# Output projection and last down projection on 14 tiles of 128 tokens instead of 16 tiles of 112

## The chip, the cores and the metric

The kernel runs on one core of a Trainium2 chip. The metric is the device time of one execution in microseconds (us); before the change it is 2908.32 us, the median of 3 runs (2905.5 to 2910.08). The engines are TensorE (PE: matmuls, with its weight loads shown apart as PEld), VectorE (DVE), ScalarE (ACT), GpSimd (POOL), and SyncE (SP), which issues most DMAs.

## The reference, cut to what matters

Two gated blocks run one after the other over x of shape 8 x 224 x 512, that is 1792 tokens of 512 features. The change touches the last step of the second cross attention and the last step of the second feed-forward block:

```python
# second cross attention, after softmax(q k) v; out: (8, 224, 1024)
out = jnp.einsum('bnf,fd->bnd', out, Wout)              # (8, 224, 512)
mu = jnp.mean(out, axis=-1, keepdims=True)
var = jnp.var(out, axis=-1, keepdims=True)
out = (out - mu) * jax.lax.rsqrt(var + EPS) * ln_scale + ln_bias
x = x + jnp.tanh(g_xattn[1]) * out
# second feed-forward on y = _layernorm(x)
gate = silu(...); up = ...                              # (8, 224, 1536), quantised
o = act_qdq(gate * up)                                  # one scale over the whole tensor
x = x + jnp.tanh(g_ffn[1]) * (o @ lpbq_dequant(w_down).T)
```

`act_qdq` rounds to 16-bit steps of one scale, taken from the largest absolute value of its whole argument.

## The kernel before, in words

Seven stages run one after the other, with a barrier of all engines between them (`Mem.__exit__`). The constants are `P` = 128 (partitions), `T` = 1792 tokens, `TT` = 112 tokens in a tile, `NT` = 4 tiles in a chunk, `CH` = 448 tokens in a chunk, `NC` = 4 chunks. Every float32 product is made of three matmuls of a high and a low part (`three`, lines 117 to 121: high by high L119, high by low L120, low by high L121; which operand is called low differs, the weights of the array come first). Names in the trace have their stage prefix cut: `p_` stands here for `p5_`, `all_` for tensors that live over all stages.

**The output projection** (`phase_attention_out`, stage p5) runs one turn per tile of 112 tokens, 16 turns, all written out in a row. The attention result lies in HBM transposed (`aT`: 1024 features by 1792 tokens). In a turn:

- SP loads a tile of `aT` (`p_aland`, 8 x 128 partitions of 112 tokens, L1464) and rows of x (`p_xt`, L1468), and stores new rows of x (L1487).
- ACT makes the high part (`p_ah`, L1535) and DVE the low part (`p_al`, L1574) of the tile two turns ahead. This pair is called the split.
- PE makes 8 x 3 = 24 matmuls with the tile as the stationary operand (128 x 112) and `Wout` as the moving one (512 columns), so that a tile's tokens lie on the partitions of the result. Then it transposes the normalised rows of the tile three turns back (4 transposes, L1632).
- DVE takes mean and variance of the result (L1590, L1594). POOL turns them into scale and bias (L1502, L1504, L1506), ACT applies them (`p_z`, L1550), POOL multiplies by the learned scale (L1525) and adds the learned bias to the next tile's x (L1512). DVE adds both (L1607), takes the statistics of the sum (L1609, L1611), POOL turns those into scale and bias again (L1502 to L1506, tile two turns back), ACT makes the normalised row (`p_y`, L1564), DVE takes its largest absolute value (L1600), PE transposes it, and ACT copies it out of PSUM (`all_y_all`, L1555).

**The projections up** (`phase_project`, stage p6a) work on chunks of 448 tokens as moving operand with stationary weights of 128 x 128, 12 matmuls for a chunk, after which ACT reads the result (L1737). The change leaves them as they are.

**The mixing and the last down projection** (`phase_mix_down`, stage p6b) first form gate times up over all tokens and its scale. Then they run tile by tile: ACT scales and rounds a tile of all 12 blocks of 128 features (`p6b_ow`, L1962) and makes its high part (`p6b_ohi`, L1966), DVE the low part (`p6b_olo`, L1992), PE makes 12 x 3 = 36 matmuls (stationary 128 x 112, moving 512 columns), DVE multiplies by the scale and adds x (`p6b_xt`, L1999), and SP stores the rows (L1922) and loads x for the tile four later (L1925). High and low part have two buffers, the PSUM results and `p6b_xt` four. The 16 tiles are 4 turns of a hardware loop (`Fori`) over chunks on PE and ACT, and 3 turns and a written-out rest on DVE.

Every engine works through its own list in program order and waits on semaphores; nothing reorders the work. The order around the change is the one that the code is written in.

## Time and profile before

| | |
|---|---|
| median of 3 runs | 2908.32 us (2905.5 to 2910.08) |
| span of the profiled execution | 2905.0 us |
| PE, PEld busy | 2621.9 us (90%), 2398.0 us (83%) |
| DVE, ACT, POOL busy | 1729.1 us (60%), 1331.3 us (46%), 526.1 us (18%) |
| DMA | 245.25 MB, mean 84 GB/s |
| mean granted TensorE clock | 0.953 |

The page gives no time of the profiled execution beside its span; the span lies 3.3 us below the median of the timed runs and 0.5 us below the fastest. In the order of time the output projection takes the stretch from 2292 to 2411 us, the projections up 2412 to 2675 us, the mixing 2675 to 2765 us and the down projection 2765 us to the end. A busy time counts overlapping matmuls once; the distance from the start of one matmul to the start of the next is what a matmul costs, and it is read from two starts and the number of matmuls between them.

### The profile page before, as it was taken

The page shows a single profiled execution, that of the slowest core. Times are in us where ns is not written, and L with a number is a line of the kernel's source. Part 1 is how long each engine was busy: PE and PEld are TensorE (multiplying, and loading weights), DVE is VectorE, ACT ScalarE, POOL GpSimd, SP SyncE. Part 2 cuts the span into 40 slices and gives each one's busy share as a digit, 9 for nine tenths or more (in the row PEclk, how much of TensorE's full clock was granted, in tenths as well). Part 3 has the DMA queues.
Part 4 walks back from the last instruction along what each step waited for, and adds up shares of the span by engine and source line. Part 5 has one row for each costly group of instructions (what it writes and reads, how often), then busy time and mean ns, then how long its engine had stood idle before and what let it go on. Part 6 is the DMA issues. An engine that isn't in the chain of part 4 may idle for free. (4 is left out here: it accounts for less than half of the span.)

```text
span 2905.0 us, 46824 instructions
## 1 busy us (share of the span) xinstructions
PE 2621.9 (90%) x16422; PEld 2398.0 (83%) x16422; DVE 1729.1 (60%) x2721; ACT 1331.3 (46%) x2306; POOL 526.1 (18%) x787
## 2 busy tenths in 40 slices
PE   4859999698999999999999999999999696997099
PEld 3548888588999999999999999999999576987067
DVE  7765566435666675666666666766665473266822
ACT  3321111224555565555555555655554344376632
POOL 3211011000111111111111111211111291011600
PEclk9979999899999999999999999999999698999599
DMA  5252222344222223222232222222221341022211
GB/s 132 76 184 68 68 91 80 101 147 126 80 76 75 81 76 107 74 77 79 72 109 74 74 75 81 76 82 71 80 73 35 105 127 35 25 93 99 103 45 44
DMA packets 176796, 245.25 MB, mean 84 GB/s; under 512 B 27339, under 2 KB 142027, under 8 KB 176660
## 3 DMA queue, kind: packets, MB, share of 16 engines
q1 hardware_dynamic: 175508, 236.15, 27.7%
q10 hardware_dynamic: 1152, 7.34, 0.6%
q8 instruction: 79, 1.29, 0.2%
q14 instruction: 57, 0.47, 0.1%
HBM read 197.30 MB, written 46.14 MB: 84 GB/s over the span
## 5 line engine op out<-in xcount | busy, mean ns | idle before, releaser
L119 PE MATMUL psum<-p_wh,p_ch 128*125 128x256 f32 x1536 | 443.1, 288 | 0.9 <-DVE p_kt L1273 0.9
L120 PE MATMUL psum<-p_wl,p_ch 128*125 128x256 f32 x1536 | 432.0, 281 | 0.0
L121 PE MATMUL psum<-p_wh,p_cl 128*125 128x256 f32 x1536 | 432.0, 281 | 0.0
L119 PE MATMUL psum<-p_ch,p_wh 128*128 128x374 f32 (+1 forms) x1024 | 344.2, 336 | 11.4 <-DVE p_cl L1264 11.4
L121 PE MATMUL psum<-p_ch,p_wl 128*128 128x374 f32 (+1 forms) x1024 | 343.9, 336 | 0.0
L120 PE MATMUL psum<-p_cl,p_wh 128*128 128x374 f32 (+1 forms) x1024 | 342.5, 335 | 0.0
L1220 ACT ACTIVATE p_p<-psum,p_negm 112x751 f32<-112x751 f32 x256 | 224.9, 884 | 256.4 <-DVE p_negm L1292 256.4
L1273 DVE TENSOR_TENSOR p_kt<-psum,p_kt 64x376 fp32r<-64x376 f32 (+1 forms) x256 | 140.0, 547 | 260.0 <-ACT p_kt L1203 258.1
L1163 POOL TENSOR_TENSOR p_hold<-p_rinv 112x1 f32<-112x1 f32 x256 | 49.5, 193 | 1342.8 <-DVE p_rinv L1299 1342.7
L119 PEld LDWEIGHTS psum<-p_wh,p_ch 128*125 128x125 f32 x1536 | 285.7, 186 | 1.1 <-DVE p_kt L1273 1.1
L120 PEld LDWEIGHTS psum<-p_wl,p_ch 128*125 128x125 f32 x1536 | 286.2, 186 | 0.0
L121 PEld LDWEIGHTS psum<-p_wh,p_cl 128*125 128x125 f32 x1536 | 285.6, 186 | 0.0
L1264 DVE TENSOR_TENSOR p_cl<-kv_land,p_ch 128x752 fp32r<-128x752 f32 x256 | 236.9, 938 | 14.3 <-ACT p_ch L1192 9.4
L1304 DVE TENSOR_TENSOR p_pl<-psum,p_ph 125x448 fp32r<-125x448 f32 (+1 forms) x384 | 227.5, 620 | 19.6 <-ACT p_ph L1228 16.3
L1164 POOL TENSOR_SCALAR p_p<-p_p,p_rinv 112x751 f32<-112x751 f32 x256 | 234.8, 917 | 0.0
L1292 DVE TENSOR_REDUCE p_negm<-psum 112x1 f32<-112x751 f32 x256 | 227.7, 929 | 9.2 <-PE psum L1387 6.6
L1203 ACT ACTIVATE p_kt<-psum 64x376 fp32r<-64x376 f32 (+1 forms) x256 | 122.6, 479 | 231.5 <-PE psum L121 230.0
L1192 ACT ACTIVATE p_ch<-kv_land 128x752 fp32r<-128x752 f32 x256 | 208.2, 830 | 3.1 <-DMA kv_land<-in_ctx_t 2.9
L1400 PE MATMUL psum<-all_ident,p_p 112*125 112x112 f32 (+1 forms) x1536 | 204.5, 270 | 4.6 <-POOL p_p L1164 4.5
L119 PEld LDWEIGHTS psum<-p_ch,p_wh 128*128 128x128 f32 x1024 | 193.0, 188 | 11.7 <-issue 11.7
L1228 ACT ACTIVATE p_ph<-psum 125x448 fp32r<-125x448 f32 (+1 forms) x384 | 195.7, 544 | 15.1 <-PE psum L1400 6.0
L120 PEld LDWEIGHTS psum<-p_cl,p_wh 128*128 128x128 f32 x1024 | 193.0, 188 | 0.0
(254 smaller groups left out, 6014.8 us busy)
## 6 DMA issues: line engine op xcount, KB each, us to landing
kv_land<-in_ctx_t SPq DMA_DIRECT2D x256, 376.0 KB, 3.3
p_q<-scratch_qT SPq DMA_DIRECT2D x64, 224.0 KB, 3.7
p_wq<-in_w_q SPq DMA_DIRECT2D x24, 384.0 KB, 3.6
scratch_wdq<-p_wt SPq DMA_DIRECT2D x24, 384.0 KB, 2.6
p_xt<-scratch_x SPq DMA_DIRECT2D x10, 896.0 KB, 6.6
kv_wland<-in_wkv SPq DMA_DIRECT2D x8, 1024.0 KB, 10.5
p_ctxn<-in_ctx SPq DMA_DIRECT2D x8, 896.0 KB, 8.4
scratch_x<-p_xt SPq DMA_DIRECT2D x8, 896.0 KB, 4.8
```

What stands on the lines that cost most here:

```text
L119: nc.tensor.matmul(out, a_hi, b_hi, start=first, stop=False)
L120: nc.tensor.matmul(out, a_hi, b_lo, start=False, stop=False)
L121: return nc.tensor.matmul(out, a_lo, b_hi, start=False, stop=last)
L1164: nc.gpsimd.tensor_scalar(p[:, n % 4, 0:MK], p[:, n % 4, 0:MK], rinv[:, n % 4:n % 4 + 1], 1.0, ALU.mult, ALU.mult).then_inc(norm_done, 1)
L1192: nc.scalar.activation(ch[:, j // 4, 2 * (j % 4):2 * (j % 4) + 2, :], land[:, j % 4], ACT.Copy).then_inc(c_hi, 1)
L1220: nc.scalar.activation(p[:, n % 4, 0:MK], psum[0:TT, 2 * i:2 * i + 2, :].rearrange("p a n -> p (a n)")[:, 0:MK], ACT.Exp, bias=negm[:, n % ...
L1228: nc.scalar.activation(ph[0:rows, (3 * h + c) % 4, :], psum[0:rows, 4 + c % 2, 0:2 * S], ACT.Copy).then_inc(at_hi, 1)
L1264: v.tensor_tensor(cl[at], land[:, j % 4], f(ch[at]), ALU.subtract).then_inc(c_lo, 1)
L1273: ins = v.tensor_tensor(kt_[DH:P, 1 - par, 2 * j + e, t0:t1], bank[DH * e:DH * (e + 1), 0:t1 - t0], f(kt_[0:DH, 1 - par, 2 * j + e, t0:t1] ...
L1292: v.tensor_reduce(negm[:, n % 4:n % 4 + 1], psum[0:TT, 2 * i:2 * i + 2, :].rearrange("p a n -> p (a n)")[:, 0:MK], AX.X, ALU.max, negate=T ...
L1304: v.tensor_tensor(pl[0:rows, (3 * h + c) % 4, :], psum[0:rows, 4 + c % 2, 0:2 * S], f(ph[0:rows, (3 * h + c) % 4, :]), ALU.subtract).then_ ...
L1400: ins = nc.tensor.transpose(psum[0:rows, 4 + c % 2, at:at + TT], p[:, (2 * h + i) % 4, r0:r0 + rows], ident[0:TT, 0:TT])
```

## The change

Both stages work on 14 tiles of 128 tokens (`NP = T // P`). In the output projection every tile, statistic and buffer gets 128 rows or columns where it had 112; the order of the operations in a turn, the depths of the buffers and the waits stay. In the down projection the hardware loops are gone: 14 tiles are written out on every engine, the helper increments that made the first waits of the loops pass are gone with them, and `x` keeps four buffers (`RX = 4`).

```diff
+NP = T // P
 def phase_attention_out(nc, psum, ident, tg, ymax, y_all, d):
-    NE = NC * NT
+    NE = NP
...
-        aland = m.sb("aland", [P, RA, KI, TT])
-        ah, al = m.sb("ah", [P, RA, KI, TT], F32R), m.sb("al", [P, RA, KI, TT], F32R)
-        scale_b, bias_b = m.sb("scale_b", [TT, D]), m.sb("bias_b", [TT, D])
-        xt = m.sb("xt", [TT, RX, D])
+        aland = m.sb("aland", [P, RA, KI, P])
+        ah, al = m.sb("ah", [P, RA, KI, P], F32R), m.sb("al", [P, RA, KI, P], F32R)
+        scale_b, bias_b = m.sb("scale_b", [P, D]), m.sb("bias_b", [P, D])
+        xt = m.sb("xt", [P, RX, D])
...
-                    sp.dma_start(aland[:, e % RA], d["aT"][:, TT * e:TT * (e + 1)].rearrange("(k p) t -> p k t", p=P)
+                    sp.dma_start(aland[:, e % RA], d["aT"][:, P * e:P * (e + 1)].rearrange("(k p) t -> p k t", p=P)
...
-                        nc.scalar.activation(y_all[:, :, TT * k:TT * (k + 1)],
-                                             psum[:, 4 + k % 2, 0:KD * TT].rearrange("p (k t) -> p k t", k=KD),
+                        nc.scalar.activation(y_all[:, :, P * k:P * (k + 1)],
+                                             psum[:, 4 + k % 2, 0:KD * P].rearrange("p (k t) -> p k t", k=KD),
...
-                            ins = three(nc, psum[0:TT, e % 4, :], ah[:, e % RA, kt, :], al[:, e % RA, kt, :],
+                            ins = three(nc, psum[0:P, e % 4, :], ah[:, e % RA, kt, :], al[:, e % RA, kt, :],
...
-                            ins = nc.tensor.transpose(psum[:, 4 + k % 2, TT * kt:TT * (kt + 1)],
-                                                      y[:, k % 2, P * kt:P * (kt + 1)], ident[0:TT, 0:TT])
+                            ins = nc.tensor.transpose(psum[:, 4 + k % 2, P * kt:P * (kt + 1)],
+                                                      y[:, k % 2, P * kt:P * (kt + 1)], ident[:, :])
...
 def phase_mix_down(nc, psum, g_, u, tg, d, umax, g2max):
-        ow = m.sb("ow", [P, NI1, TT])
-        ohi, olo = m.sb("ohi", [P, 2, NI1, TT], F32R), m.sb("olo", [P, 2, NI1, TT], F32R)
-        xt = m.sb("xt", [TT, NT, D])
+        RX = 4
+        ow = m.sb("ow", [P, NI1, P])
+        ohi, olo = m.sb("ohi", [P, 2, NI1, P], F32R), m.sb("olo", [P, 2, NI1, P], F32R)
+        xt = m.sb("xt", [P, RX, D])
...
-                with act.Fori(0, NC) as c:
-                    for n in range(NT):
-                        act.wait_ge(o_lo, c * NT + n + 1)
-                        hold(act, act_held)
-                        nc.scalar.activation(ow[:, :, :], g_[:, :, bass.ds(c * CH + n * TT, TT)], ACT.Copy,
+                for e in range(NP):
+                    if e:
+                        act.wait_ge(o_lo, e)
+                    nc.scalar.activation(ow[:, :, :], g_[:, :, P * e:P * (e + 1)], ACT.Copy,
...
-                with pe.Fori(0, NC) as c:
-                    for n in range(NT):
-                        pe.wait_ge(o_lo, c * NT + (n + 1 + 1))
-                        pe.wait_ge(x_new, c * NT + n + 1)
-                        for kt in range(NI1):
-                            ins = three(nc, psum[0:TT, n, :], ohi[:, n % 2, kt, :], olo[:, n % 2, kt, :],
-                                        wh[:, kt, :], wl[:, kt, :], kt == 0, kt == NI1 - 1)
-                        ins.then_inc(out_ready, 1)
+                for e in range(NP):
+                    pe.wait_ge(o_lo, e + 1)
+                    if e >= RX:
+                        pe.wait_ge(x_new, e - RX + 1)
+                    for kt in range(NI1):
+                        ins = three(nc, psum[:, e % RX, :], ohi[:, e % 2, kt, :], olo[:, e % 2, kt, :],
+                                    wh[:, kt, :], wl[:, kt, :], kt == 0, kt == NI1 - 1)
+                    ins.then_inc(out_ready, 1)
```

VectorE, output projection, the end of the last two turns that still split a tile; before (the lines are those of the kernel before):

```order
1211 L1590 BN_STATS p_st<-psum 112x6
1212 L1594 BN_AGGR p_mv<-p_st 112x2
1213 L1574 TENSOR_TENSOR p_al<-p_aland,p_ah 128x896
1214 L1600 TENSOR_REDUCE all_ymax<-p_y 112x1
1215 L1607 TENSOR_TENSOR p_xt<-p_xt,p_z 112x512
1216 L1609 BN_STATS p_st<-p_xt 112x6
1217 L1611 BN_AGGR p_mv<-p_st 112x2
```

The same turn of the changed kernel, where every line number of this stage is higher by one:

```order
1197 L1591 BN_STATS p_st<-psum 128x6
1198 L1595 BN_AGGR p_mv<-p_st 128x2
1199 L1575 TENSOR_TENSOR p_al<-p_aland,p_ah 128x1024
1200 L1601 TENSOR_REDUCE all_ymax<-p_y 128x1
1201 L1608 TENSOR_TENSOR p_xt<-p_xt,p_z 128x512
1202 L1610 BN_STATS p_st<-p_xt 128x6
1203 L1612 BN_AGGR p_mv<-p_st 128x2
```

The order is the same. Only the low part of the split has more elements in a partition (1024 instead of 896); the other operations have more partitions and as many elements in each.

VectorE, the beginning of the down projection before, with the hardware loop that starts at its second row:

```order
1372 L1992 SCALAR_TENSOR_TENSOR p6b_olo<-p6b_ow,p6b_ohi 128x1344
1373 L2003 UNCONDITIONAL_BRANCH
1374 L2003 ISA
1375 L1992 SCALAR_TENSOR_TENSOR p6b_olo<-p6b_ow,p6b_ohi 128x1344
1376 L1997 REGISTER_ALU
1377 L1998 ISA
1378 L1999 SCALAR_TENSOR_TENSOR p6b_xt<-psum,p6b_tgo,p6b_xt 112x512
```

And in the changed kernel (`x2` is two instructions in a row):

```order
1358 L1988 SCALAR_TENSOR_TENSOR p6b_olo<-p6b_ow,p6b_ohi 128x1536 x2
1359 L1996 SCALAR_TENSOR_TENSOR p6b_xt<-psum,p6b_tgo,p6b_xt 128x512
1360 L1988 SCALAR_TENSOR_TENSOR p6b_olo<-p6b_ow,p6b_ohi 128x1536
1361 L1996 SCALAR_TENSOR_TENSOR p6b_xt<-psum,p6b_tgo,p6b_xt 128x512
1362 L1988 SCALAR_TENSOR_TENSOR p6b_olo<-p6b_ow,p6b_ohi 128x1536
```

The branches and register instructions are gone, the alternation of low part and closing operation stays. On TensorE the loop of 4 x 36 matmuls becomes 14 x 36 = 504 matmuls in a row.

## Rows read from the trace of the kernel before

**Rows 1.** Busy time by stretch: output projection, down projection (columns: stretch, its length, busy and count by engine)

```profile
2302.00:2412.00 110.00, 101.36 (x448) 74.52 (x448) 71.31 (x117) 47.57 (x67) 86.38 (x128) 0.93 0.48 131
2765.00:2902.00 137.00, 135.53 (x576) 101.62 (x576) 35.57 (x32) 41.20 (x30) 0.00 (x0) 0.99 0.15 46
```

**Rows 2.** Chain that ended last, start of the down projection (start us, us, what)

```profile
2760.82 1.42 ACT p6b_ow L1962
2762.26 1.33 ACT p6b_ohi L1966
2763.62 1.57 DVE p6b_olo L1992
2765.31 0.76 PE psum L119
```

**Rows 3.** Timeline of VectorE, first and last closing operation of 16

```profile
2775.59 0.75 DVE L1999 SCALAR_TENSOR_TENSOR p6b_xt<-psum,p6b_tgo,p6b_xt 112x512 f32<-112x512 f32 x1 [5.86 <-PE psum L121]
...
2900.88 0.75 DVE L1999 SCALAR_TENSOR_TENSOR p6b_xt<-psum,p6b_tgo,p6b_xt 112x512 f32<-112x512 f32 x1 [7.61 <-PE psum L121]
```

**Rows 4.** Groups by line and shape: weight loads of 128 and of 112 columns

```profile
L119 PEld LDWEIGHTS psum<-p6a_yh,p6a_wh 128*128 128x128 f32 x384 | 73.2, 191 | 26.9 <-issue 15.4 <-ACT all_y_all L1737 4.4
...
L119 PEld LDWEIGHTS psum<-p6b_wh,p6b_ohi 128*112 128x112 f32 x192 | 33.7, 176 | 105.2 <-issue 94.5
```

**Rows 5.** Timeline of ScalarE in the projections up, two chunks in a row

```profile
2668.88 0.63 ACT L1737 ACTIVATE all_y_all<-psum,p6a_sy 128x448 f32<-128x448 f32 x1 [1.84 <-PE psum L121]
...
2671.36 0.63 ACT L1737 ACTIVATE all_y_all<-psum,p6a_sy 128x448 f32<-128x448 f32 x1 [1.84 <-PE psum L121]
```

**Rows 6.** Timeline of VectorE, statistics of the results, nine turns apart

```profile
2339.55 0.70 DVE L1590 BATCH_NORM_STATS2 p_st<-psum 112x6 f32<-112x512 f32 x1 [1.53 <-PE psum L121]
...
2394.03 0.70 DVE L1590 BATCH_NORM_STATS2 p_st<-psum 112x6 f32<-112x512 f32 x1 [1.53 <-PE psum L121]
```

**Rows 7.** Timeline: normalised row on ScalarE, its transposes on TensorE

```profile
2338.51 0.82 ACT L1564 ACTIVATE p_y<-p_xt,p_rs 112x512 f32<-112x512 f32 x1
...
2339.38 0.60 PE L1632 MATMUL psum<-all_ident,p_y 112*128 112x112 f32 x4
```

**Rows 8.** Timeline of VectorE (two splits) and GpSimd (one turn)

```profile
2316.92 1.06 DVE L1574 TENSOR_TENSOR p_al<-p_aland,p_ah 128x896 fp32r<-128x896 f32 x1
...
2340.38 1.55 DVE L1574 TENSOR_TENSOR p_al<-p_aland,p_ah 128x896 fp32r<-128x896 f32 x1
...
2339.69 1.30 POOL L1512 TENSOR_TENSOR p_xt<-p_xt,p_bias_b 112x512 f32<-112x512 f32 x1
2341.07 0.91 POOL L1502 TENSOR_SCALAR p_rs<-p_mv 112x1 f32<-112x1 f32 x1
...
2343.34 0.19 POOL L1502 TENSOR_SCALAR p_rs<-p_mv 112x1 f32<-112x1 f32 x1
...
2345.74 1.30 POOL L1512 TENSOR_TENSOR p_xt<-p_xt,p_bias_b 112x512 f32<-112x512 f32 x1
```

**Rows 9.** Timeline, start of the output projection: ScalarE, TensorE, third tile, second result

```profile
2299.79 0.93 ACT L1535 ACTIVATE p_ah<-p_aland 128x896 fp32r<-128x896 f32 x1
...
2301.99 0.77 PE L119 MATMUL psum<-p_wh,p_ah 128*112 128x512 f32 x1 [14.20 <-DVE p_al L1574]
...
2312.13 0.95 ACT L1535 ACTIVATE p_ah<-p_aland 128x896 fp32r<-128x896 f32 x1 [7.04 <-DMA p_aland<-scratch_aT]
...
2316.09 0.70 DVE L1590 BATCH_NORM_STATS2 p_st<-psum 112x6 f32<-112x512 f32 x1 [1.88 <-PE psum L121]
```

**Rows 10.** DMA issues of the output projection (count, KB each, median us to landing)

```profile
p_aland<-scratch_aT SPq DMA_DIRECT2D x16, 448.0 KB, 4.4
```

**Rows 11.** Timeline, last operation of the output projection

```profile
2410.79 0.54 ACT L1555 ACTIVATE all_y_all<-psum 128x448 f32<-128x448 f32 x1 [1.10 <-PE psum L1632]
```

**Rows 12.** Timeline of TensorE, the matmul at which the clock doubled, in both stages

```profile
2307.67 0.49 PE L120 MATMUL psum<-p_wl,p_ah 128*112 128x512 f32 x1
...
2768.43 0.51 PE L120 MATMUL psum<-p6b_wl,p6b_ohi 128*112 128x512 f32 x1
```

More of the change, by code:

```diff
@@ L1589, in _ @@
                         dve.wait_ge(out_ready, e + 1)
-                        own.step(v.bn_stats(st1[:, e % 2, :], psum[0:TT, e % 4, :]))
+                        own.step(v.bn_stats(st1[:, e % 2, :], psum[0:P, e % 4, :]))
                         own.wait()
@@ L1889, in phase_mix_down @@
             s("scales"), s("g_scaled"), s("u_scaled"), s("u_whole"), s("mixed"), s("o_max"), s("tgo_ready"))
[L1890 removed]
+        x_in, x_out = [s(f"x_in{i}") for i in range(RX)], [s(f"x_out{i}") for i in range(RX)]
         o_scaled, o_hi, o_lo, out_ready, x_new = s("o_scaled"), s("o_hi"), s("o_lo"), s("out_ready"), s("x_new")
[L1892 removed]
         u_pool, u_vector, _ = overall_scale(nc, m, "um", umax[:, :], su[:, :], iu[:, :])
@@ L1908, in _, with rows @@
             def _(sp):
-                def rows(name, c, n):
-                    return d[name][CH * c + TT * n:CH * c + TT * (n + 1), :]
+                def rows(name, e):
+                    return d[name][P * e:P * (e + 1), :]
                 for j in range(WS):
                     sp.dma_start(part(wraw, j), d["wdq"][2 * KD + j]).then_inc(w_in[j], 16)
-                for n in range(NT):
-                    sp.dma_start(xt[:, n, :], rows("x3", 0, n)).then_inc(x_in[n], 16)
+                for e in range(RX):
+                    sp.dma_start(xt[:, e, :], rows("x3", e)).then_inc(x_in[e], 16)
                 for j in range(RU, NI1):
@@ L1918, in _ @@
                     sp.dma_start(u[:, j % RU, :], d["upT"][P * order[j]:P * (order[j] + 1), :]).then_inc(u_in[j % RU], 16)
-                for c in range(NC):
-                    for n in range(NT):
-                        sp.wait_ge(x_new, NT * c + n + 1 + NT)
-                        sp.dma_start(rows("out", c, n), xt[:, n, :]).then_inc(x_out[n], 16)
-                        sp.wait_ge(x_out[n], 16 * (c + 1))
-                        if c + 1 < NC:
-                            sp.dma_start(xt[:, n, :], rows("x3", c + 1, n)).then_inc(x_in[n], 16)
+                for e in range(NP):
+                    sp.wait_ge(x_new, e + 1)
+                    sp.dma_start(rows("out", e), xt[:, e % RX, :]).then_inc(x_out[e % RX], 16)
+                    sp.wait_ge(x_out[e % RX], 16 * (e // RX + 1))
+                    if e + RX < NP:
+                        sp.dma_start(xt[:, e % RX, :], rows("x3", e + RX)).then_inc(x_in[e % RX], 16)
             @block.gpsimd
@@ L1954, in _ @@
                         nc.scalar.activation(part(wh, j - 3), part(wraw, j - 3), ACT.Copy).then_inc(w_hi, 1)
[L1955 to L1956 removed]
                 act.wait_ge(o_steps, 5)
[L1958 to L1966 removed]
+                for e in range(NP):
+                    if e:
+                        act.wait_ge(o_lo, e)
+                    nc.scalar.activation(ow[:, :, :], g_[:, :, P * e:P * (e + 1)], ACT.Copy,
+                                         bias=MAGIC, scale=io[:, :]).then_inc(o_scaled, 1)
+                    act.wait_ge(o_scaled, e + 1)
+                    if e >= 2:
+                        act.wait_ge(out_ready, e - 1)
+                    nc.scalar.activation(ohi[:, e % 2], ow[:, :, :], ACT.Copy, bias=-MAGIC).then_inc(o_hi, 1)
             @block.vector
```

64 lines of the change are left out of this document (25 added, 39 removed).

## The prediction

> **What bounds the kernel now.** I read the busy times of the two stretches first, then the chain that ended last, then the timelines of the two stages engine by engine. The reader is to see in the first view that both stages lie on TensorE: it is busy 101.4 of 110 us and 135.5 of 137 us, at a granted clock of 0.93 and 0.99, that is nearly all the time at 2.4 GHz [rows 1]. The chain shows that nothing but TensorE's matmuls stands between the first low part of the down projection and its last closing operation [rows 2, 3].
>
> The down projection is the simple stage. The closing operations of 16 tiles start at 2775.59 to 2900.88 us [rows 3]: 15 turns in 125.29 us, 8.353 us a tile, and with 36 matmuls a tile 232.0 ns a matmul. DVE sits idle 5 to 8 us before each of them, released by the matmuls [rows 3], so ACT, DVE and the DMAs have room.
>
> The output projection looks the same and is not quite. A turn lasts (2394.03 - 2339.55) / 9 = 6.053 us [rows 6], 24 matmuls and four transposes. But the normalised row that is transposed is finished on ACT at 2338.51 + 0.82 = 2339.33 us and the transposes begin at 2339.38 us [rows 7], in every turn: TensorE finishes its matmuls just as the row arrives. The row hangs on GpSimd, which is never idle in a turn: from one bias addition to the next it is 2345.74 - 2339.69 = 6.05 us, without a gap that the timeline marks [rows 8]. One of its small operations takes 0.91 us where its twin in the same turn takes 0.19 us, and it ends (2341.98 us) just when DVE's split ends (2340.38 + 1.55 = 2341.93 us). The split takes 1.55 us there and 1.06 us with GpSimd idle; for its first 0.6 us the bias addition still ran (until 2340.99 us) [rows 8]. So the two engines block each other, and this stage has two bounds that lie within some hundredths of a microsecond: TensorE, and a circle of DVE and GpSimd.
>
> **The change part by part.** The sum is made against the profiled execution, whose span is 2905.0 us; the median of the runs shown is 3.3 us more, and the savings are taken from that median.
>
> *Two tiles fewer in the down projection.* A matmul's price here is set by the 512 moving columns, and these stay; the stationary operand grows from 112 to 128 columns. If the step stays 232.0 ns, 14 tiles save 2 x 8.353 = 16.7 us. What does 128 stationary columns cost? The trace has them with 448 moving columns: a chunk of 12 matmuls takes 2671.36 - 2668.88 = 2.48 us, 206.7 ns a matmul [rows 5]. At 2.4 GHz, 448 columns take 186.7 ns, so 20.0 ns come on top; with 512 columns and 112 wide weights 213.3 of 232.0 ns are columns and 18.7 ns come on top. I take the difference, 1.3 ns: 504 x 1.3 ns = +0.7 us. The ends are 0 (the longer weight load, 191 against 176 ns [rows 4], lies under a running matmul in both) and 206.7 x 512 / 448 - 232.0 = 4.2 ns (the whole step grows with columns), +2.1 us.
>
> *Start and end of the down projection.* Before the first matmul stand scaling, high part and low part of the first tile: 1.42 + 1.33 + 1.57 = 4.32 us [rows 2], each with 12 x 128 elements for 12 x 112. One seventh more is +0.6 us, on the path. For later tiles the same three take some 4.9 us and have a turn of 8.4 us: hidden. The last closing operation has as many elements in a partition as before (0.75 us); its store moves 256 KB for 224 KB, +0.1 us with its share of the tail. The stage: -16.7 + 0.7 + 0.6 + 0.1 = -15.3 us.
>
> *The loops written out.* Branches and register work go from all engines. TensorE shows no wait at them now (the turn is 8.35 us on average, 36 even steps), so I give it 0; the cost of fetching more instructions is a rival below.
>
> *Two turns fewer in the output projection.* 2 x 6.053 = -12.1 us. Of the 14 turns left, 11 have transposes beside them (the first three have none). In each, DVE's split has 1024 elements for 896: 1.06 x 8 / 7 = 1.21 us, +0.15 us. As GpSimd's next small operation waits for the end of the split, and GpSimd has no idle time, its whole circle gets longer by that: 6.20 us a turn, 11 x 0.15 = +1.65 us. Queued behind that operation are the scale and bias of this tile and of the one two turns back, behind these ACT's normalised row, and for this TensorE waits before its transposes. GpSimd's and DVE's other operations keep their length, since only their partitions grow. Ends: 0, when TensorE and not the circle had been the bound; and 0.30 us a turn, 3.3 us, when the start of the split also moves against the bias addition by as much again. The 3 turns without transposes and the 1.3 ns a matmul: +0.1 us.
>
> The Trainium skill has a rule for this ("SBUF — State Buffer", section "SBUF: two separate sides"): DVE and GpSimd share a pair of ports, an operation of DVE with two inputs from SBUF and one of GpSimd exclude each other, and the loser waits for the whole instruction. The trace agrees (0.91 against 0.19 us). By this rule a longer split costs its whole 0.15 us a turn, and the time comes out at 2883.5 us; by a shared bandwidth, which would let both run, it would be nearer 0, and the time 2881.9 us.
>
> *Start of the output projection.* TensorE waits 14.2 us for the first tile's low part [rows 9], after weights and tile have been loaded. The tile's load has 512 KB for 448 KB; at 448 KB in 4.4 us [rows 10] 64 KB more are +0.6 us if all of it shows and 0 if it lies behind the weights; I take 0.3. High and low part of the tile, 0.93 and 1.06 us, get +0.13 and +0.15. Together +0.6 us. The third tile is late already: ACT waits 7.0 us for its load until 2312.13 us, its low part is ready some 2.1 us later, and TensorE needs it about when DVE takes up the second result (2316.09 us) [rows 9], 1.8 us of room. A seventh more in five loads ahead of it eats most of that; I count nothing and keep 1 us for the range.
>
> Another rule of the skill bears on this load ("DMA: Bandwidth & Descriptors", section "Specifications"): a DMA reaches its rate only from pieces of 512 B on. The pieces of `aT` grow from 448 to 512 B, and by the rule the loads get faster, not slower; the sum would then lose the 0.3 us and a little more, 2883 us. No row of this trace separates size and number of pieces.
>
> *End of the output projection.* After the last result, statistics, transposes and copies of three tiles run one after the other until 2411.3 us [rows 11]. Their GpSimd and most DVE and ACT parts do not grow; transposes and copies (0.54 us [rows 11]) grow by a seventh, three or four times: +0.3 us. The stage: -12.1 + 1.65 + 0.1 + 0.6 + 0.3 = -9.45 us.
>
> *Sum:* -15.3 - 9.45 = -24.8 us: a span of 2880.2 us, and from the median 2908.3 - 24.8 = 2883.5 us.
>
> **The rivals.**
>
> *GpSimd's circle gives much more back.* If the longer split pushes GpSimd's two long operations (1.30 us each) against DVE's others, GpSimd waits for a whole split (1.21 us) and a whole addition besides (0.7 us) in a turn that holds some 4.9 us of its own work: 6.8 us instead of 6.05. Then 11 x 0.75 = 8.2 us go, 6.6 us more than in my sum: 2890 us. For it: GpSimd has no idle time now. Against it: the order of operations is fixed, every turn from 2333 us on is alike, and all of it shifts together.
>
> *The change does not save matmul time.* If a matmul's price went with its stationary columns, 14 tiles of 128 would cost what 16 of 112 do, and only the longer starts and ends would stay: 2908.3 + 0.6 + 0.6 + 0.4 = 2909.9 us. Against it: 128 wide weights with 448 columns cost 206.7 ns and 112 wide with 512 cost 232.0 ns [rows 3, 5]; the moving columns decide.
>
> *The straight code cannot be fetched fast enough (slower than before).* TensorE's down projection goes from a loop of 144 matmuls to 504 in a row. If fetching held every matmul to 300 ns instead of 232, 504 x 68 ns = 34 us would be lost, and the time would be 2918 us. It decides from 24.8 us / 504 = 49 ns a matmul on. Against it: the output projection is written out already, with 24 matmuls a turn, and fits 24 steps and four transposes into 6.05 us.
>
> *The clock.* The clock doubled 5.7 us after the first matmul in one stage and 3.1 us after it in the other [rows 2, 9, 12]. A start that moves can turn the one into the other: 2.6 us at half speed are 1.3 us, either way and in each stage. This is no case of its own but part of the range.
>
> **How the numbers follow.** My case has a chance of 0.83. Its own range: downwards without the 1.65 us of the circle, the 0.7 us of the steps, the 0.3 us of the load and with 1.3 us from the clock it is 2879.5 us; upwards with 1.65 us more in the circle, 1.4 us more in the steps, 1 us for the third tile and 1.3 us from the clock 2888.9 us. GpSimd's rival has 0.09, no saving 0.02, the fetch 0.03, and 0.03 is left for more than I count. The range 2879 to 2889 us holds the own case and leaves out the rest. About 0.2% (5.8 us) is what a measurement can tell from no change: faster is the own case, the GpSimd rival and most of the rest, 0.95; within 0.2% the case without saving, 0.02; slower 0.03.
>
> **What would show each step.** In the changed profile the closing operations of the down projection are 8.35 to 8.50 us apart (8.40 by my sum), and the first matmul comes 0.6 us later after the scale is known; 10.8 us apart (36 x 0.30) would be the fetch rival. In the output projection the statistics of the results are 6.20 us apart; 6.05 to 6.10 would say that TensorE was the bound, 6.8 the rival. The split beside the bias addition takes about 1.70 us and GpSimd's blocked operation still ends with it. The first matmul comes 0.6 us later after the load's issue. A shift of the stages before the output projection or of the mixing by more than 2 us would be something that I have not seen.

## The result: 31 us faster, 6 us more than forecast

The changed kernel takes 2876.5 us (median; 2875.8 to 2883.3), the kernel before in the same comparison 2907.7 us (2905.5 to 2910.1): a ratio of 0.9896, 95% interval 0.9884 to 0.9909. The forecast was 2883.5 us with a range from 2879 to 2889. The sign held, and so did the two largest terms (two tiles fewer in either stage) and the circle of GpSimd and VectorE. The matmul's step in the down projection went the other way than forecast. The saving was 31.1 us and not 24.8, and the time lies below the range. In a later comparison (e10 below) the changed kernel took 2879.5 us (2875.1 to 2883.2), 27.7 us less than the kernel before beside it, so its runs spread over the lower edge of the range; the forecast is some 4 to 7 us too high.

The profiled execution has a span of 2874.8 us for 2905.0, 30.2 us less. First the busy times by stretch, for the output projection, for the projections up between the two changed stages (nothing of it was edited), and for the down projection:

```profile
2303.00:2403.00 100.00, 89.99 (x392) 70.69 (x392) 65.99 (x104) 43.97 (x59) 77.36 (x112) 0.93 0.48 145
2416.00:2660.00 244.00, 239.24 (x1152) 220.22 (x1152) 131.18 (x88) 142.51 (x164) 21.12 (x13) 0.97 0.15 53
2754.00:2872.00 118.00, 116.92 (x504) 96.27 (x504) 33.39 (x27) 39.62 (x26) 0.00 (x0) 0.98 0.16 52
```

The first row's 392 are 336 matmuls and 56 transposes, for 384 and 64 in [rows 1]. Both changed stages still lie on TensorE. The middle stretch in the kernel before:

```profile
2425.00:2672.00 247.00, 242.08 (x1152) 219.32 (x1152) 130.34 (x89) 143.11 (x164) 21.07 (x13) 0.98 0.15 52
```

The same 1152 matmuls keep TensorE busy 2.8 us less, though nothing of theirs was edited. Now the timeline of the down projection after the change (start, us, engine and line, what): the first tile's three steps, the first matmul, the matmul at which the clock doubled, and the first and the last of 14 closing operations.

```profile
2748.74 1.57 ACT L1959 ACTIVATE p6b_ow<-p_gate,p6b_io 128x1536 f32<-128x1536 f32 x1 [13.51 <-DVE p6b_io L1672]
2750.34 1.48 ACT L1964 ACTIVATE p6b_ohi<-p6b_ow 128x1536 fp32r<-128x1536 f32 x1
2751.93 1.76 DVE L1988 SCALAR_TENSOR_TENSOR p6b_olo<-p6b_ow,p6b_ohi 128x1536 fp32r<-128x1536 f32 x1 [3.03 <-ACT p6b_ohi L1964]
...
2753.83 0.77 PE L120 MATMUL psum<-p6b_wh,p6b_ohi 128*128 128x512 f32 x1 [94.36 <-DVE p6b_olo L1988]
...
2759.09 0.53 PE L120 MATMUL psum<-p6b_wh,p6b_ohi 128*128 128x512 f32 x1
...
2764.89 0.75 DVE L1996 SCALAR_TENSOR_TENSOR p6b_xt<-psum,p6b_tgo,p6b_xt 128x512 f32<-128x512 f32 x1 [6.28 <-PE psum L122]
...
2870.96 0.75 DVE L1996 SCALAR_TENSOR_TENSOR p6b_xt<-psum,p6b_tgo,p6b_xt 128x512 f32<-128x512 f32 x1 [7.41 <-PE psum L122]
```

13 turns in 106.07 us are 8.159 us a tile and 226.6 ns a matmul, against 8.353 us and 232.0 ns [rows 3] (232.2 ns without the first of the 15 turns, which is 0.1 us shorter). The forecast had 233.3 ns: the matmul became shorter where it was to become longer. From the scaling of the first tile to the last closing operation the stage took 140.06 us before [rows 2, 3] and 122.22 us after: 17.8 us less, for 15.3 forecast.

The output projection (first tile on ScalarE, the first matmul, the statistics of two results seven turns apart, one turn's row, transposes, bias addition, split and blocked operation, and the end):

```profile
2292.80 0.40 SPq L1473 DMA_DIRECT2D p_wland<-in_wout  x1
...
2303.10 0.79 PE L120 MATMUL psum<-p_wh,p_ah 128*128 128x512 f32 x1 [14.28 <-DVE p_al L1575]
...
2334.79 0.70 DVE L1591 BATCH_NORM_STATS2 p_st<-psum 128x6 f32<-128x512 f32 x1 [1.41 <-PE psum L122]
...
2378.01 0.70 DVE L1591 BATCH_NORM_STATS2 p_st<-psum 128x6 f32<-128x512 f32 x1 [1.38 <-PE psum L122]
...
2359.76 1.29 POOL L1513 TENSOR_TENSOR p_xt<-p_xt,p_bias_b 128x512 f32<-128x512 f32 x1
2360.39 1.74 DVE L1575 TENSOR_TENSOR p_al<-p_aland,p_ah 128x1024 fp32r<-128x1024 f32 x1
2361.14 1.04 POOL L1503 TENSOR_SCALAR p_rs<-p_mv 128x1 f32<-128x1 f32 x1
...
2401.31 0.60 ACT L1556 ACTIVATE all_y_all<-psum 128x512 f32<-128x512 f32 x1 [1.21 <-PE psum L1633]
```

A turn is (2378.01 - 2334.79) / 7 = 6.174 us, for 6.053 before [rows 6] and 6.20 forecast. The split takes 1.74 us (1.70 forecast), and GpSimd's blocked operation ends with it, at 2362.18 against 2362.13 us. In the kernel before, the first load of the stage was issued 1.0 us earlier:

```profile
2291.78 0.40 SPq L1472 DMA_DIRECT2D p_wland<-in_wout  x1
```

So the stage took 2411.33 - 2291.78 = 119.55 us before [rows 11] and 2401.91 - 2292.80 = 109.11 us after: 10.4 us less, for 9.45 forecast. From its end to the scaling ahead of the down projection, 349.49 us became 346.83: 2.7 us less, for 0 forecast. With 1.0 us given away ahead of the load and 0.3 us saved behind the last closing operation, 17.8 + 10.4 + 2.7 - 1.0 + 0.3 = 30.2 us, the whole difference of the spans.

### The profile page after: what moved, and what is told of

It reads as the page before. It is cut to its first block and busy times, and to the rows that moved or that the text cites. A ratio compares the mean times of both kernels' runs of the same rounds, so it can differ in the third digit from the quotient of the medians.

```text
span 2874.8 us, 46379 instructions
## 1 busy us (share of the span) xinstructions
PE 2587.7 (90%) x16294; PEld 2389.6 (83%) x16294; DVE 1722.6 (60%) x2703; ACT 1326.7 (46%) x2294; POOL 516.4 (18%) x771
## 3 DMA queue, kind: packets, MB, share of 16 engines
q1 hardware_dynamic: 173332, 236.21, 27.7%
q10 hardware_dynamic: 1152, 7.34, 0.6%
```

## The experiments

Three things were to be explained: the matmul of the down projection, the stretch that nobody edited, and whether the circle of GpSimd and VectorE (each waiting for the other within a turn) is real.

### The two halves of the change, each alone

**e1**: the new output projection with the old down projection; **e2**: the reverse. No other edit.

> The output projection works on 14 tiles of 128, the down projection stays at 16 tiles of 112 in its loops. From the traces: the output projection ends 10.4 us earlier against its own start (9.4 in the span, with 1.0 of later start), so 2907.7 - 10.4 = 2897 us if the first quantised projection between them keeps its step of 206.7 ns a matmul. Theory F (two patterns): that untouched stage of 1152 matmuls runs in one of two repeating patterns, 206.7 or 202.7 ns, and which one is settled by how it comes out of an interruption; then the step is one of just these two values in each stretch and nothing between, and the time is 2897 (slow pattern) down to 2893 (fast throughout). Rival C (the change of the output projection itself shifts it, by its straight code standing ahead of the stage): 202.7 ns throughout, 2893. Down projection, theory W (the width of the tile sets its step): 232.2 ns, as it was.

> The down projection works on 14 tiles of 128 in straight code, the output projection stays at 16 tiles of 112. From the traces, the stage from its first load to the end took 230.0 us before and 211.5 after: 18.4 less, so 2907.7 - 18.4 = 2889 us with the first projection's step at 206.7 ns, 2885 with it at 202.7 throughout. Theory F (two patterns by chance of the interruptions): either value, in stretches. Rival C (output projection shifts it): 206.7, as before, since everything ahead of it is the kernel before. The matmul of the down projection: 226.7 ns with theory W and with theory S alike.

Measured: e1 2897.6 us (2893.5 to 2900.2), e2 2887.6 us (2886.2 to 2889.5), the kernel before in the same comparison 2906.7 us (2902.3 to 2910.0). That is 9.1 and 19.1 us, together 28.2. The two parts add up to the whole within the spread of the runs, and each is near what the traces gave it (10.4, or 9.4 with the load issued 1.0 us later, and 18.1 with the 0.3 us of the end). The down projection's turns were 8.36 us in e1 and 8.160 us in e2.

### Straight code, width, or place: the matmul of the down projection

**e3** writes the old 16 turns out, in tiles of 112. **e4** is the changed kernel with 112 of the 128 columns:

```
-three(nc, psum[:, e % RX, :], ohi[:, e % 2, kt, :], olo[:, e % 2, kt, :],
+three(nc, psum[0:TT, e % RX, :], ohi[:, e % 2, kt, 0:TT], olo[:, e % 2, kt, 0:TT],
```

> The kernel before with one difference: the down projection is written out as 16 turns of straight code instead of the loops on the engines, still in tiles of 112. Theory W (the 128 wide stationary tile is what made the matmul 5.5 ns shorter): 232.2 ns a matmul, turn 8.353 us, time 2907 us, no change. Rival S (the loop costs the matmul its time, or gives it another pattern): about 226.7 ns, 576 matmuls x 5.5 = 3.2 us less, 2904 us.

> The changed kernel, but each of the 14 turns of the down projection loads only 112 of the tile's 128 columns as stationary tile and multiplies and closes those alone; 16 tokens of each tile are left out of that product. Code, buffers, splits and addresses are those of the changed kernel. Theory W: the step goes back to 232.2 ns, 504 x 5.5 = 2.8 us more, 2879 us. Rival S: 226.7 ns, 2876.5 us.

First and last closing operation, e3 and then e4:

```profile
2772.01 0.75 DVE L1995 SCALAR_TENSOR_TENSOR p6b_xt<-psum,p6b_tgo,p6b_xt 112x512 f32<-112x512 f32 x1 [5.66 <-PE psum L121]
...
2897.41 0.75 DVE L1995 SCALAR_TENSOR_TENSOR p6b_xt<-psum,p6b_tgo,p6b_xt 112x512 f32<-112x512 f32 x1 [7.61 <-PE psum L121]
```

```profile
2762.36 0.75 DVE L1996 SCALAR_TENSOR_TENSOR p6b_xt<-psum,p6b_tgo,p6b_xt 112x512 f32<-112x512 f32 x1 [6.34 <-PE psum L122]
...
2869.49 0.75 DVE L1996 SCALAR_TENSOR_TENSOR p6b_xt<-psum,p6b_tgo,p6b_xt 112x512 f32<-112x512 f32 x1 [7.49 <-PE psum L122]
```

e3: 15 turns in 125.40 us, 232.2 ns a matmul, 2907.0 us. Straight code changes nothing. e4: 13 turns in 107.13 us, 8.241 us, 228.9 ns. That was neither theory's number: with 112 columns the step does not go back to 232.2 ns, and it does not stay at 226.7 either. What e4 keeps of the changed kernel is where the tiles lie: 512 bytes apart, not 448. So the place came up as a third theory, and three kernels varied it. **e6** gives the kernel before rows of 128 for its 112 columns, **e7** and **e12** give the changed kernel rows of 144 and 160 (the writes and reads take 0:P of each row):

```
 e6  -ohi, olo = m.sb("ohi", [P, 2, NI1, TT], F32R), ...
     +ohi, olo = m.sb("ohi", [P, 2, NI1, P], F32R), ...
 e7  +ohi, olo = m.sb("ohi", [P, 2, NI1, P + 16], F32R), ...
 e12 +ohi, olo = m.sb("ohi", [P, 2, NI1, P + 32], F32R), ...
```

> The kernel before, 16 tiles of 112 in loops, but the two buffers of rounded halves in the down projection keep each tile's 112 columns in rows of 128, so that a stationary tile starts every 512 bytes and not every 448. Theory L (where the stationary tiles lie is 3.3 ns of the 5.5 ns step): 228.9 ns a matmul, turn 8.24 us, 576 x 3.3 = 1.9 us less, 2904.8 us against 2906.7. Rival (the 228.9 ns of the changed kernel with 112 columns came from its straight code or from another thing in it): 232.2 ns, 2906.7 us.

> The changed kernel, but the two buffers of rounded halves in the down projection keep each tile's 128 columns in rows of 144, so that a stationary tile starts every 576 bytes. Theory L (the place of the stationary tiles sets part of the step): more than 226.7 ns, of the order of 3 ns more, 504 x 3 = 1.5 us more, 2878 us. Rival (only the packed rows of 112 were bad, or the width alone counts): 226.7 ns, 2876.5 us.

> The changed kernel with the two buffers of rounded halves in rows of 160 columns (640 bytes between stationary tiles; 448 gave 232.2 ns, 512 gave 226.7, 576 gave 231.7). Theory L1 (what counts is whether the distance is a multiple of 128 bytes, so that all tiles lie alike): 226.7 ns, turn 8.16 us. Rival L2 (any distance other than that of packed tiles of 128 costs, or a larger one costs more): 231 ns or more, turn 8.3 us.

Closing operations, e6 (the second and the last of 16), then e7 and e12 (the first and the last of 14):

```profile
2779.50 0.75 DVE L1999 SCALAR_TENSOR_TENSOR p6b_xt<-psum,p6b_tgo,p6b_xt 112x512 f32<-112x512 f32 x1 [5.25 <-PE psum L121]
...
2894.86 0.75 DVE L1999 SCALAR_TENSOR_TENSOR p6b_xt<-psum,p6b_tgo,p6b_xt 112x512 f32<-112x512 f32 x1 [7.49 <-PE psum L121]
```

```profile
2766.10 0.75 DVE L1996 SCALAR_TENSOR_TENSOR p6b_xt<-psum,p6b_tgo,p6b_xt 128x512 f32<-128x512 f32 x1 [6.37 <-PE psum L122]
...
2874.52 0.75 DVE L1996 SCALAR_TENSOR_TENSOR p6b_xt<-psum,p6b_tgo,p6b_xt 128x512 f32<-128x512 f32 x1 [7.59 <-PE psum L122]
```

```profile
2764.41 0.75 DVE L1996 SCALAR_TENSOR_TENSOR p6b_xt<-psum,p6b_tgo,p6b_xt 128x512 f32<-128x512 f32 x1 [6.29 <-PE psum L122]
...
2872.90 0.75 DVE L1996 SCALAR_TENSOR_TENSOR p6b_xt<-psum,p6b_tgo,p6b_xt 128x512 f32<-128x512 f32 x1 [7.60 <-PE psum L122]
```

e6: 14 turns in 115.36 us, 228.9 ns, in the old loops and old tiles. e7: 13 turns in 108.42 us, 231.7 ns, with 128 columns. e12: 13 turns in 108.49 us, 8.345 us, 231.8 ns, so "a multiple of 128 bytes apart" (L1) is refuted. Times: e6 2903.9 us against 2905.9 (ratio 0.9993, interval 0.9983 to 1.0003, so its shorter step is seen in the trace and its time is not told from no change), e7 2882.1, e12 2878.9 in a single run. Of e7's 5.6 us above the changed kernel's first median, only 13 or 14 turns of 0.18 us, 2.5 us, are this effect; the rest is spread.

What is it about the place? **e13** and **e14** put a small buffer ahead of the two buffers of halves, of 64 and of 256 bytes, **e15** puts one of 64 bytes ahead of the weights as well, so that weights and halves move together:

```
 e13 +pad = m.sb("pad", [P, 16])     # before ohi, olo
 e14 +pad = m.sb("pad", [P, 64])     # before ohi, olo
 e15 +pad = m.sb("pad", [P, 16])     # before wh, wl
```

> The changed kernel with a small buffer of 64 bytes a partition ahead of the two buffers of rounded halves, so that every stationary tile of the down projection lies 64 bytes further on; distances stay 512 bytes. Theory L3 (the place of each tile counts: 64 bytes off is the slow place, and rows of 448 or 576 bytes put every second tile there): clearly over 231.7 ns a matmul, some 236 ns, since now all tiles and not half of them lie there. Rival L1 (only that the distance is a multiple of 128 bytes counts): 226.7 ns.

> The changed kernel with a small buffer of 256 bytes a partition ahead of the two buffers of rounded halves. Theory L4 (the place of a stationary tile within a stretch of 256 bytes sets the step: 512 bytes apart all lie alike, 640 apart on two places, 448 or 576 apart on four): 226.7 ns a matmul, as without the buffer. Rival L5 (any shift against the buffers ahead costs, or the place is counted in another length): 231 ns or more.

> The changed kernel with a small buffer of 64 bytes a partition ahead of all buffers of the down projection, so that the moving operand (the weights) is shifted by 64 bytes together with the stationary tiles. Theory L6 (what counts is how the stationary tile lies against the moving operand, each within 256 bytes): 226.7 ns. Rival L7 (the stationary tile's own place counts): 233.3 ns, as when it alone was shifted.

First and last closing operation of e13, of e14, and then of e15:

```profile
2764.00 0.75 DVE L1997 SCALAR_TENSOR_TENSOR p6b_xt<-psum,p6b_tgo,p6b_xt 128x512 f32<-128x512 f32 x1 [6.43 <-PE psum L122]
...
2873.20 0.75 DVE L1997 SCALAR_TENSOR_TENSOR p6b_xt<-psum,p6b_tgo,p6b_xt 128x512 f32<-128x512 f32 x1 [7.65 <-PE psum L122]
```

```profile
2767.94 0.75 DVE L1997 SCALAR_TENSOR_TENSOR p6b_xt<-psum,p6b_tgo,p6b_xt 128x512 f32<-128x512 f32 x1 [5.26 <-PE psum L122]
...
2874.02 0.75 DVE L1997 SCALAR_TENSOR_TENSOR p6b_xt<-psum,p6b_tgo,p6b_xt 128x512 f32<-128x512 f32 x1 [7.41 <-PE psum L122]
```

```profile
2774.99 0.75 DVE L1997 SCALAR_TENSOR_TENSOR p6b_xt<-psum,p6b_tgo,p6b_xt 128x512 f32<-128x512 f32 x1 [6.25 <-PE psum L122]
...
2881.07 0.75 DVE L1997 SCALAR_TENSOR_TENSOR p6b_xt<-psum,p6b_tgo,p6b_xt 128x512 f32<-128x512 f32 x1 [7.41 <-PE psum L122]
```

e13: 13 turns in 109.20 us, 233.3 ns: the slowest of all, with nothing moved but 64 bytes (236 ns had been expected). e14: 13 turns in 106.08 us, 226.7 ns: a shift of 256 bytes does nothing. e15: 13 turns in 106.08 us, 226.7 ns: when the weights shift by the same 64 bytes, the loss is gone. Each of the three is a single execution, but the step is steady: the changed kernel, e2, e5, e9, e10 and e11, with the same down projection, all have 226.7 ns. (e15's single run of 2887.0 us is long for another reason: its output projection began some 10 us later than in the changed kernel. That reason was not looked for.)

Together:

| kernel | columns | bytes between tiles | shift of the first tile against the weights | ns a matmul |
|---|---|---|---|---|
| before, e1, e3 | 112 | 448 | 0 | 232.2 |
| e4, e6 | 112 | 512 | 0 | 228.9 |
| e7 | 128 | 576 | 0 | 231.7 |
| e12 | 128 | 640 | 0 | 231.8 |
| e13 | 128 | 512 | 64 | 233.3 |
| changed, e2, e14, e15 | 128 | 512 | 0, 256, 0 | 226.7 |

The shift is counted within 256 bytes, for the first tile, from the sizes of the buffers between weights and halves. What e13, e14 and e15 show is that with rows of 512 bytes the place of the stationary tiles against the moving operand counts: 64 bytes off costs 6.6 ns a matmul, 256 bytes off nothing. A reading that would cover the row lengths too is that each tile pays for its own place within 256 bytes: rows of 448 and 576 bytes put three of four tiles off, rows of 640 every second one.

The single steps, from one matmul's start to the next, bear out half of that. Averaged from the fourth turn to the last but one, they lie between 226 and 228 ns in the changed kernel. In the kernel before they run from 224 to 239 ns in a pattern that repeats every 12 matmuls, that is every four tiles, and so does e7's (226 to 236 ns), while e12's repeats about every two tiles: just when the rows come back to the same place within 256 bytes. But in e7 and e12 the tiles at shift 0 do not have the 226.7 ns that this reading wants. In e12 they average 231.3 ns a matmul and those 128 bytes off 232.3 ns; in e7 they have 232.7 ns, and no other place has more. Counted one matmul earlier, by those under which a tile's three weight loads run, shift 0 has 230.8 ns in e12 and 233.7 ns in e7; only the kernel before fits then, with 228.7 ns. So the three row lengths that are no multiple of 256 bytes cost 3 to 5 ns on average, and a tile's own place does not say what that tile pays; what does was not tested. Three shifts and four row lengths, in one stage and one data type, are behind this, and why the chip does so was not tried. Of the 5.5 ns gained, 3.3 ns came from the place (232.2 to 228.9) and 2.2 ns from going from 112 to 128 columns in that place. The Trainium skill ("SBUF — State Buffer", section "A bandwidth-pool intuition that's wrong (but worth ruling out)") gives TensorE a second, independent read port for the weight loads; that leads one to expect no such effect, and e13 against e15 shows one, 6.6 ns a matmul. The measurement decides.

### The stretch that nobody edited

The chunks of the projections up leave ScalarE a copy each. Two copies in the first half of this stage, of the kernel before (41 chunks apart), then of the changed kernel (40 chunks apart):

```profile
2440.85 0.64 ACT L1737 ACTIVATE p_gate<-psum,p6a_sy 128x448 f32 x1 [1.33 <-PE psum L121]
...
2542.53 0.64 ACT L1737 ACTIVATE p_gate<-psum,p6a_sy 128x448 f32 x1 [1.84 <-PE psum L121]
```

```profile
2438.71 0.63 ACT L1738 ACTIVATE p_gate<-psum,p6a_sy 128x448 f32 x1 [1.80 <-PE psum L122]
...
2535.99 0.63 ACT L1738 ACTIVATE p_gate<-psum,p6a_sy 128x448 f32 x1 [1.80 <-PE psum L122]
```

2.480 and 2.432 us for 12 matmuls, 206.7 and 202.7 ns. Within the kernel before's own trace both occur: after the pause in the middle of the stage it runs at 202.7 ns, and from 2611 us at 206.7 ns again. Each value holds unchanged for many chunks, and one goes over into the other only where TensorE had waited: at the pause in the middle, or in the kernel before at 2611 us, where two matmuls together came 0.18 us late. All 1152 matmuls at one or the other would differ by 4.6 us. **e8** is the kernel before once more, **e10** the changed kernel once more:

> The kernel before once more, unchanged, for a second look at the first quantised projection. Theory F (two patterns by chance): its 1152 matmuls need not stand where they stood, at 206.7 ns but for some 170; stretches at 202.7 in other places or throughout would show it, and the span is 2900 to 2905 accordingly. Rival C (the code ahead of the stage settles the pattern): the same stretches as the first time, mean 206.0 ns.

> The changed kernel once more, unchanged, beside the others. Theory F (two patterns by chance in the first quantised projection): its matmuls at 206.7 or 202.7 ns in any mixture, 2876 to 2881 us, and with more runs a spread of several us like that of the kernel before (2902 to 2915); the first runs (2876.5 three times) had the fast pattern. Rival C (the changed code ahead of the stage settles it): 202.7 ns throughout and 2876.5 us again in most runs.

The last chunks of the stage in e8, and then in e10:

```profile
2667.95 0.64 ACT L1737 ACTIVATE all_y_all<-psum,p6a_sy 128x448 f32<-128x448 f32 x1 [1.80 <-PE psum L121]
2670.38 0.63 ACT L1737 ACTIVATE all_y_all<-psum,p6a_sy 128x448 f32<-128x448 f32 x1 [1.79 <-PE psum L121]
```

```profile
2661.61 0.64 ACT L1738 ACTIVATE all_y_all<-psum,p6a_sy 128x448 f32<-128x448 f32 x1 [1.84 <-PE psum L122]
2664.09 0.63 ACT L1738 ACTIVATE all_y_all<-psum,p6a_sy 128x448 f32<-128x448 f32 x1 [1.84 <-PE psum L122]
```

The same program ends the stage with 2.48 us a chunk in one execution [rows 5] and with 2.43 in another, in both kernels and in opposite directions. So the code does not settle it there, and what the end of the stage gave in the compared pair is luck of the draw: some 1.1 us (23 chunks of 0.05 us). For the first half, which gave more (50 chunks, some 2.4 us), luck is not shown. It ran at 206.7 ns in three of five profiled executions with the old output projection (before, e2, e8; not e3, e6) and in none of twelve with the new one. Chance alone, how the stage is entered, or the places of its buffers (the buffer of maxima ahead of them has 14 columns for 16) could be behind that. No run separates them, and it stays open.

### The circle of GpSimd and VectorE

**e5** moves VectorE's maximum over y behind the second moments of the turn. **e9** takes the bias addition from GpSimd to the end of VectorE's turn. **e11** leaves the bias addition out, so that x lacks the bias.

```
 e9, in the turn of GpSimd:
 -    if e + 1 < NE:
 -        bias(e + 1)
     in the turn of VectorE (bias adds with v.tensor_tensor there):
      v.bn_aggr(mv2[:, k % 2, :], st2[:, k % 2, :]).then_inc(mv2_ready, 1)
 +    if e + 1 < NE:
 +        bias(e + 1)
```

> The changed kernel with one step of VectorE moved in the output projection: the maximum over y of an older tile (0.67 us) stands behind the second statistics of a turn instead of ahead of the residual addition (GpSimd gets one wait for y more, which keeps its small buffers safe). Theory V (VectorE's order is the circle that makes TensorE wait for y): y is ready 0.67 us earlier, TensorE's wait of about 0.2 us a turn ahead of the transposes is gone, turn 6.17 to about 6.0 us, 11 turns, 1.9 us less: 2874.6 us. Rival G (GpSimd's chain or the late split of the next tile is as late): turn stays at 6.15 or more, 2876.5 us.

> The changed kernel, but in the output projection the addition of the bias (1.29 us a tile on GpSimd) is VectorE's last step of a turn, where VectorE stood idle for about 1.4 us. Theory K (the circle is GpSimd's two tile-wide operations, and then VectorE's low part of the split, which cannot run beside them: 1.29 + 1.29 + 1.08 us and GpSimd's small steps fill the turn of 6.17): the low part no longer waits for the bias addition and takes about 1.1 us in place of 1.74, TensorE's wait ahead of the transposes is gone, turn 6.17 to about 6.0 us, 2 us less: 2875 us. Rival V (VectorE's own sum is the circle, 4.9 us of work with the bias): turn 6.2 us or more, 2877 us.

> The changed kernel with the bias addition of the output projection left out: GpSimd writes a single small column in its place, so the bias is missing from x and from the output. Theory K: GpSimd has 1.2 us less a turn and VectorE nothing more; the low part takes about 1.1 us, turn at TensorE's own time, about 6.0 us, as in the turns of the end (5.99): 2875 us. If a GpSimd operation of one tile's width is on the circle and not just the wait for TensorE, nothing of the turn above 6.0 is left; rival V: turn stays 6.17, 2877 us.

Statistics of results in e5, seven turns apart:

```profile
2338.92 0.70 DVE L1593 BATCH_NORM_STATS2 p_st<-psum 128x6 f32<-128x512 f32 x1 [1.38 <-PE psum L122]
...
2382.50 0.70 DVE L1593 BATCH_NORM_STATS2 p_st<-psum 128x6 f32<-128x512 f32 x1 [1.40 <-PE psum L122]
```

e5 failed its expectation: 43.58 / 7 = 6.226 us a turn, longer by 0.05, at 2877.1 us. In the changed kernel VectorE's addition stretches the third of GpSimd's small operations, 0.55 us where its twin takes 0.27; in e5 the addition comes earlier and stretches the second, 0.88 us for 0.55, and leaves the third at 0.27. Together that is +0.05 us on GpSimd, as much as the turn grew. So moving VectorE's maximum did not shorten the circle; it moved the point at which one engine holds the other. e9, statistics of results eight turns apart, and the split and GpSimd's operations in one turn:

```profile
2338.32 0.70 DVE L1590 BATCH_NORM_STATS2 p_st<-psum 128x6 f32<-128x512 f32 x1 [0.28 <-PE psum L122]
...
2386.18 0.70 DVE L1590 BATCH_NORM_STATS2 p_st<-psum 128x6 f32<-128x512 f32 x1 [1.30 <-PE psum L122]
```

```profile
2357.04 1.19 DVE L1567 TENSOR_TENSOR p_al<-p_aland,p_ah 128x1024 fp32r<-128x1024 f32 x1
2357.22 1.06 POOL L1503 TENSOR_SCALAR p_rs<-p_mv 128x1 f32<-128x1 f32 x1 [0.82 <-DVE p_mv L1594]
...
2361.11 0.81 ACT L1557 ACTIVATE p_y<-p_xt,p_rs 128x512 f32<-128x512 f32 x1 [0.26 <-POOL p_rs L1507]
2361.98 0.42 PEld L1634 LDWEIGHTS psum<-all_ident,p_y 128*128 128x128 f32 x4 [0.20 <-ACT p_y L1557]
```

(2386.18 - 2338.32) / 8 = 5.983 us a turn, as theory K had it. The split now takes 1.19 us for 1.74, and the small operation next to it is still blocked by it to its end (2358.28 against 2358.23 us). e11, statistics of results seven turns apart:

```profile
2333.30 0.70 DVE L1591 BATCH_NORM_STATS2 p_st<-psum 128x6 f32<-128x512 f32 x1 [1.88 <-PE psum L122]
...
2374.80 0.70 DVE L1591 BATCH_NORM_STATS2 p_st<-psum 128x6 f32<-128x512 f32 x1 [1.76 <-PE psum L122]
```

41.50 / 7 = 5.93 us a turn. How long TensorE waits is seen from the start of a turn's last matmul to the start of the transposes: 0.23 us in e11, where the row is ready 0.25 us early, 0.265 us in the kernel before, and 0.38 to 0.44 us in the changed kernel. In e9 it is 0.23 and 0.28 us in turns that alternate, so the wait is gone in every second turn only, where it had been expected to go from all of them. A turn of TensorE alone is therefore 5.93 us with tiles of 128, shorter than the 6.05 us before; the circle made it 6.17. One tile-wide operation on GpSimd was the difference between a turn of TensorE and a longer one. Over some ten turns e9 saves 2 us; its runs took 2876.9 us (2874.4 to 2879.2) beside 2879.5 (2875.1 to 2883.2) for e10, e11 2873.7 us. The intervals of e9 and e10 against the kernel before, 0.9874 to 0.9907 and 0.9884 to 0.9917, overlap: the shorter turn is shown in the trace, a shorter kernel only made likely.

## Why the forecast was right in kind and too small

**Two tiles fewer in the down projection, 16.7 us:** right, by e2 and e3. No fetching cost appeared: 36 even steps a turn, 226 to 228 ns each.

**The matmul's step, +0.7 us: this is the step that failed.** It took the time beyond the moving columns as a property of the shape, and read it from a stage in which tiles of 128 have 206.7 ns. Measured was 226.6 ns, 5.4 ns under the old step: 504 x 5.4 = -2.7 us, 3.4 us from the forecast, and outside its bounds of 0 and +4.2 ns. Both numbers it subtracted were misread. The 232.0 ns held 3.3 ns that the rows of 448 bytes cost (e6), and the 206.7 ns was one of two values of the same stage. The prediction took the 36 steps of a turn for even; the trace of the kernel before has single steps from 224 to 239 ns, which could have been a sign. With 202.7 ns the same difference would have been -2.7 ns a matmul, half of what came. A bound below zero was missing, although nothing in the rows excluded a gain.

**Start and end of the down projection, +0.7 us:** from the scaling to the first matmul it was 4.49 us [rows 2] and became 5.09 us, +0.6 as forecast. What follows the last closing operation got 0.3 us shorter, for 0.1 longer. The clock was the part of the range that came up: TensorE began at 1.2 GHz after 94 us without a matmul, and the granted clock went to 2.4 GHz in the matmul at 2759.09 us, 5.3 us after the first, for 3.1 us before [rows 2, 12]. 2.1 us more at half speed cost 1.1 us. Sum up to the last closing operation: -16.7 - 2.7 + 0.6 + 1.1 = -17.7, for 17.8 measured.

**Two turns fewer in the output projection, 12.1 us, and the circle, +1.65 us:** right. A turn grew by 0.12 us for 0.15, the split by what its elements say (1.06 to 1.19 us where nothing holds it), and e9 and e11 show that the circle was what bound it. The first turn with transposes was not foreseen: it took 6.95 us for 6.27, as TensorE waited 0.79 us for its row. With it the circle cost 1.8 us. The rule cited for it (the Trainium skill, "SBUF — State Buffer", section "SBUF: two separate sides") agrees with the traces before, after, e5 and e9: GpSimd's small operation beside the split ends 0.05 us behind the split's end.

**The start, +0.6 us:** 10.21 us from the first load's issue to the first matmul before, 10.30 after: +0.1. The tile's longer load lay behind the weights' after all; the loads' median went from 4.4 [rows 10] to 4.9 us without TensorE noticing. That is 102 and 104 KB a microsecond, so pieces of 512 bytes for 448 gave no gain that shows. The third tile did not keep TensorE waiting either, though its split ran beside a small GpSimd operation of the first tile, which took 1.15 us for 0.27.

**Turns without transposes:** put at a little more, they got 0.13 us shorter each (5.57 to 5.44 us), 24 matmuls at 226.7 ns: the step misjudged in the down projection was misjudged here too. Sum of the stage -10.4 for -9.45.

**Stages not edited, 0:** they gave 2.7 us and lost 1.0 us, as the first load of the output projection was issued that much later. The gain is mostly the pattern of the projections up: over the 1152 matmuls the mean step fell from 206.0 to 202.7 ns, 3.8 us. Part of it was lost again after the pause in the middle of that stage. TensorE's first matmul behind it and the one in which the clock doubled, kernel before and then the changed one:

```profile
2570.90 0.74 PE L119 MATMUL psum<-p6a_yh,p6a_wh 128*128 128x448 f32 x1 [3.77 <-DVE p6a_wl L1802]
...
2574.05 0.41 PE L121 MATMUL psum<-p6a_yh,p6a_wl 128*128 128x448 f32 x1
```

```profile
2559.40 0.73 PE L120 MATMUL psum<-p6a_yh,p6a_wh 128*128 128x448 f32 x1 [4.14 <-DVE p6a_wl L1803]
...
2564.41 0.55 PE L121 MATMUL psum<-p6a_yl,p6a_wh 128*128 128x448 f32 x1
```

The pause was 0.4 us longer, and TensorE stayed at 1.2 GHz for 5.0 us and not 3.1, 1 us more lost.

**The rivals:** GpSimd's long circle (6.8 us a turn), no saving, and slow fetching all did not occur: 6.17 us, 31 us, and an unbroken 226.6 ns.

Between the spans the forecast missed 30.2 - 24.8 = 5.4 us: 3.4 us of a misjudged step, 1.0 us in the output projection, 1.7 us (2.7 - 1.0) in stages nobody touched, 0.4 us behind the last closing operation, less 1.1 us of clock. The other executions show the share of chance: with e10's 2879.5 us, or with e1 and e2 added up (2906.7 - 28.2 = 2878.5 us), the miss is 4 to 5 us.

## What to carry to other kernels

When tiles get wider, look also at where they now begin: a row of 448 bytes for a tile of 112 columns costs every matmul 3.3 ns in this kernel, and padding the buffer to 512 takes that back without touching the loop (576 x 3.3 ns = 1.9 us, too little to be told in the kernel's time, e6). A step of a matmul read from another stage is good to a few ns only; with 500 matmuls behind it, give it a bound on either side of zero. And where two engines block each other, moving work within one of them can make it worse (e5), while moving one tile-wide operation to the other side shortens the turn (e9).

## What the hardware showed unexpectedly

A matmul's step depended on the place of the stationary tiles against the moving operand: 226.7 ns in the best case and with 256 bytes of shift, 233.3 ns with 64 bytes, and back to 226.7 ns when both were shifted by 64.

One and the same stage of matmuls with 448 columns ran in one of two fixed steps, 202.7 or 206.7 ns, for tens of microseconds at a time, and left one for the other only where TensorE had waited, for as little as 0.18 us. On 1152 matmuls that is up to 4.6 us in a kernel of 2900; the runs of the kernel before spread over 2902 to 2915 us, and how much of that it makes was not measured.
